# Rank weights on 128 partitions, and PSUM as two rings of four banks, in a gated cross-attention and FFN block

### Which function is being tuned?

```
x = x + tanh(g_xattn) * xattn(layernorm(x), ctx)
x = x + tanh(g_ffn)   * ffn(layernorm(x))

xattn: kv     = rope(ctx)                                   # 64 columns
       per head h of 16:
       q_big  = (xn @ Wq[h].T) @ w_kc_q[h]                  # 256 -> 128 -> 192
       q_r    = q_big @ W_qr[h]                             # 192 -> 64
       k_r    = kv @ W_kr[h]                                # 64 -> 64
       ctx_c  = softmax(q_r @ k_r.T) @ kv
       out   += ctx_c @ w_kc_kv[h].T @ Wo[h]

ffn:   thought = layernorm(x)[last row] @ agg_w + b
       4 times: thought += gelu(layernorm(thought) @ d1 + b) @ d2 + b
       out     = layernorm(x + sigmoid(x @ gate_w + b) * (thought @ bc_w + b))
```

### What does the change do?

The two parts are independent of each other in the code.

1. The rank weights are laid out anew by the host. For each pair of heads `rank` holds 640 floats on 128 partitions: rank columns 0 to 127 of w_kc_q for both heads (2 x 128), their columns 128 to 191 (the even head on partitions 0 to 63, the odd head on 64 to 127, 128 floats), and W_qr in four pieces of 64, of which the two for the last 64 columns are filled with zeros on the other head's partitions. One DMA for each group brings both. `wkr` holds W_kr for a pair on 128 partitions as a block of two, zero outside its two blocks. So `qrT` has two parts of 128 rows in place of two of 96, with as many matmuls, one ACT copy takes all 128 partitions of the result, the copy by DVE is gone, and `qk` has 4 matmuls of 128 columns for a group in place of 8 of 64.
2. PSUM is two rings of four banks: `max_ring` (`qk`, `smax`, `qrT`, `st`) on banks 0 to 3, `rest_ring` (all else) on 4 to 7. All of `SLOTS` has new numbers.

```diff
-JQ = DCQ // 2
+RANK = 3 * P + 4 * R
...
     "sp": {
-        "load_consts": (1,),
-        "load_wkcqT": (2, 4, 8, 9),
+        "load_consts": (0,),
+        "load_rank": (2, 4, 6, 12),
...
 RINGS = {
-    "max_ring": ("qk", "smax"),
-    "score_ring": ("qrT", "st"),
-    "ctx_ring": ("foldB", "pv"),
-    "misc_ring": ("kvT", "xT", "foldA", "gq", "shiftT", "ctxT", "out", "yT", "gate", "thoughtT", "agg",
+    "max_ring": ("qk", "smax", "qrT", "st"),
+    "rest_ring": ("foldB", "pv", "kvT", "xT", "foldA", "gq", "shiftT", "ctxT", "out", "yT", "gate", "thoughtT", "agg",
                   "up", "down", "downT", "bc", "bc_rows"),
 }
+
+RING_BANKS = {"max_ring": (0, 1, 2, 3), "rest_ring": (4, 5, 6, 7)}
...
+                if name == "load_wkr":
+                    sp.dma_start(wkr[:, :, :], t["wkr"]).then_inc(wkr_in, 16)
+                if name == "load_rank":
+                    ps2 = slice(HG // 2 * e[1], HG // 2 * (e[1] + 1))
+                    sp.dma_start(rank[:, ps2, :], t["rank"][:, ps2, :]).then_inc(rank_in[e[1]], 16)
...
                 if name == "qrT":
                     filled(act, e)
-                    act.activation(qrT_cols(e[1], 1), bank(e)[upper, 0:HG // 2 * P].rearrange("p (i k) -> p i k", k=P),
-                                   ACT.Copy).then_inc(qrT_odd_copied, 1)
+                    act.activation(qrT[:, e[1] % 2, :], bank(e)[:, 0:HG // 2 * P], ACT.Copy
+                                   ).then_inc(free[place[e]], 1)
...
-                if name == "qrT":
-                    dve.wait_ge(qrT_odd_copied, e[1] + 1)
-                    filled(dve, e)
-                    dve.tensor_copy(qrT_cols(e[1], 0), bank(e)[lower, 0:HG // 2 * P].rearrange("p (i k) -> p i k", k=P)
-                                    ).then_inc(free[place[e]], 1)
...
+                    pe.wait_ge(rank_in[g], 16)
+                    for i in range(HG // 2):
+                        w = rank[:, HG // 2 * g + i, :]
+                        for part in range(2):
                             for odd in range(2):
+                                keys = w[:, P:2 * P] if part else w[:, 2 * P * odd:2 * P * odd + P]
+                                queries = w[:, 3 * P + R * (2 * part + odd):3 * P + R * (2 * part + odd + 1)]
+                                ins = pe.matmul(bank(e)[64 * odd:64 * odd + 64, i * P:(i + 1) * P], queries, keys,
+                                                start=(part == 0), stop=(part == 1))
...
+                    for i in range(HG // 2):
                         for k in (0, 64):
+                            ins = pe.matmul(bank(e)[k:k + 64, 2 * i * DC:2 * (i + 1) * DC],
+                                            qrT[:, g % 2, i * P + k:i * P + k + 64],
+                                            wkr[:, HG // 2 * g + i, :], start=True, stop=True)
```

More of the change, by code:

```diff
@@ L51 @@
     "pe": {
[L52 to L61, removed]
@@ L76 @@
[L76 to L80, removed]
+        "kvT": (0, 5),
+        "qrT": (1, 2, 7, 13),
+        "qk": (3, 4, 10, 15),
+        "foldA": (8, 9, 14, 19),
+        "foldB": (24, 25, 41, 42),
+        "xT": (6, 23, 53, 112),
+        "gq": (11, 12, 21, 22, 30, 31, 36, 37, 88, 89, 92, 100, 168, 169, 172, 175),
+        "smax": (16, 17, 18, 20, 26, 27, 28, 29, 32, 33, 34, 38, 39, 47, 50, 51, 54, 55, 56, 58, 63, 68, 69, 71, 77,
+            78, 81, 82, 83, 85, 86, 87, 107, 109, 118, 120, 121, 123, 124, 125, 138, 139, 144, 145, 150, 153, 154, 155,
+            173, 174, 179, 180, 183, 189, 194, 195, 201, 202, 208, 209, 210, 214, 217, 218),
@@ L81 @@
+        "down": (133, 164, 190, 216),
+        "downT": (136, 167, 193, 219),
+        "bc": (230,),
+        "bc_rows": (234, 235, 236),
+        "keep": (275,),
     },
     "dve": {
[L83 to L90, removed]
@@ L91 @@
-        "smax": (25, 26, 27, 29, 33, 34, 36, 37, 40, 41, 42, 43, 47, 48, 49, 50, 57, 58, 60, 61, 63, 64, 66, 67, 68,
[4 rows of a table removed]
[L96 to L111, removed]
+        "kvT": (4, 6),
+        "foldA": (7, 9, 19, 21),
+        "foldB": (28, 29, 48, 49),
@@ new lines @@
+        "x_stats": (0, 1, 8, 10, 11, 12, 16, 17),
+        "x_norm": (2, 3, 13, 18, 39, 45, 51, 52),
+        "xT": (5, 27, 50, 99),
+        "gq": (14, 15, 25, 26, 34, 37, 42, 43, 79, 80, 82, 91, 144, 146, 149, 151),
+        "smax": (20, 22, 23, 24, 30, 31, 32, 33, 35, 36, 38, 40, 41, 44, 46, 47, 54, 55, 56, 57, 58, 62, 63, 64, 67,
[4 rows of a table added]
+        "ctxT": (65, 66, 95, 96, 121, 122, 138, 142, 173, 174, 195, 196, 217, 218, 225, 230),
+        "out_rest": (72, 103, 135, 154, 180, 206, 226, 233),
+        "y_stats": (73, 104, 136, 155, 181, 208, 227, 234),
@@ L112 @@
+        "f_norm": (199, 200, 207, 215, 223, 237, 242, 243),
     },
     "act": {
[L114 to L122, removed]
[3 rows of a table removed]
-        "ctxT": (40, 43, 61, 62, 70, 72, 89, 93, 108, 110, 123, 125, 135, 143, 144, 145),
@@ L127 @@
-        "yT": (63, 79, 103, 119, 132, 136, 146, 147),
-        "gate": (82, 105, 130, 131, 137, 142, 148, 149),
-        "up": (66, 73, 91, 101),
-        "bc_rows": (115, 116, 118),
+        "g_tanh": (11,),
+        "kvT": (0, 5),
+        "qrT": (1, 2, 7, 14),
+        "qk": (3, 4, 10, 16),
+        "foldA": (8, 9, 15, 17),
+        "foldB": (21, 22, 29, 36),
+        "xT": (6, 20, 38, 67),
+        "gq": (12, 13, 18, 19, 23, 24, 26, 27, 51, 52, 54, 58, 89, 91, 94, 95),
+        "shiftT": (25, 39, 50, 57, 79, 85, 112, 115),
[3 rows of a table added]
@@ L316, in gated_cross_attention_ffn @@
         rope_t = sb("rope_t", [P, NB // 2, LB, DC], F32, stage)
-        wkrT = sb("wkrT", [R, H * DC], F32, stage)
-        wqr = sb("wqr", [JQ, H, 2, R], F32, stage)
-        wkcqT = sb("wkcqT", [JQ, H, 2, P], F32, stage)
-        qrT = sb("qrT", [R, 2, HG * P], F32, stage)
+        wkr = sb("wkr", [P, H // 2, 2 * DC], F32, stage)
+        rank = sb("rank", [P, H // 2, RANK], F32, stage)
+        qrT = sb("qrT", [P, 2, HG // 2 * P], F32, stage)
         qk = sb("qk", [P, 2, HG * DC], F32, stage)
```

143 lines of the change are left out of this document (73 added, 70 removed), and 24 rows, old and new, of the table SLOTS.

### What does the profiler show before the change?

One profiled execution on the slowest core, in us unless ns is written; L12 is line 12 of the kernel. 1 busy time (PEld: TensorE's weight loads), 2 busy tenths in 40 slices (PEclk: granted clock), 3 DMA queues, 4 the chain that ended last, 5 costly groups with the idle time before them and its releaser, 6 DMA issues.

```text
span 211.4 us, 6214 instructions
## 1 busy us (share of the span) xinstructions
PE 193.6 (92%) x2533; PEld 169.7 (80%) x2533; DVE 169.2 (80%) x399; ACT 96.6 (46%) x177; POOL 71.9 (34%) x151
## 2 busy tenths in 40 slices
...
GB/s 172 229 250 337 416 416 238 102 5 99 3 199 105 0 5 102 51 3 3 33 72 3 28 75 5 3 0 3 5 172 31 2 3 51 0 44 13 25 25 50
DMA packets 10499, 17.85 MB, mean 84 GB/s; under 512 B 1052, under 2 KB 6436, under 8 KB 9960
## 3 DMA queue, kind: packets, MB, share of 16 engines
...
## 4 chain that ended last, share of the span: by engine, by line
PE 57%; DVE 20%; POOL 8%; DMA 5%; issue 5%; ACT 2%; SPq 1%; POOLq 0%; DVEq 0%; ACTq 0%
PE ps L1032 9%; PE ps L1019 7%; PE ps L1000 6%; PE ps L1021 6%; PE ps L900 4%; DMA wqr<-in_wqr 4%; PE ps L901 4%; PE ps L902 4%; PE ps L936 4%; DVE row_max L749 3%; DVE bn L675 2%; PE ps L1121 2%; PE ps L1110 2%; PE ps L1081 2%; PE ps L1042 2%
## 5 line engine op out<-in xcount | busy, mean ns | idle before, releaser
L638 ACT ACTIVATE probs<-ps 128x512 f32<-128x512 f32 x64 | 36.2, 596 | 33.8 <-PE ps L1021 32.9
L749 DVE TENSOR_REDUCE row_max<-ps 128x2 f32<-128x512 f32 x64 | 41.7, 681 | 5.6 <-PE ps L1000 5.1
L556 POOL TENSOR_SCALAR var_eps<-mean_var 128x1 f32<-128x1 f32 (+1 forms) x29 | 7.3, 251 | 114.0 <-DVE mean_var L676 113.4
L1032 PEld LDWEIGHTS ps<-kv,probs 128*64 128x64 f32 x1024 | 31.2, 137 | 3.0 <-issue 2.0
L1032 PE MATMUL ps<-kv,probs 128*64 128x65 f32 x1024 | 33.6, 223 | 0.0
L1019 PE MATMUL ps<-q_hi,kv_lo 128*128 128x512 f32 x64 | 28.3, 443 | 0.2 <-DMA q_hi<-shift 0.2
L1021 PE MATMUL ps<-q_split,kv_hi 128*128 128x512 f32 x64 | 25.5, 398 | 0.0
L1000 PE MATMUL ps<-kv_hi,q_split 128*128 128x256 f32 x128 | 24.9, 300 | 0.4 <-DVE q_split L743 0.4
L1000 PEld LDWEIGHTS ps<-kv_hi,q_split 128*128 128x128 f32 x128 | 19.1, 189 | 3.9 <-issue 1.9
L900 PE MATMUL ps<-xT_lo,A_hi 128*128 128x256 f32 x64 | 18.9, 295 | 0.1
L900 PE MATMUL ps<-B_lo,ctxT_hi 128*128 128x256 f32 x64 | 18.5, 289 | 0.0
(11 more groups left out here) (133 smaller groups left out, 405.7 us busy)
## 6 DMA issues: line engine op xcount, KB each, us to landing
...
wq<-in_wq SPq DMA_DIRECT2D x4, 512.0 KB, 12.5
...
w_rest<-in_d_w SPq DMA_DIRECT2D x2, 1024.0 KB, 12.8
...
x<-in_x SPq DMA_DIRECT2D x2, 256.0 KB, 10.3
```

The lines of the kernel that those rows point to most:

```text
L638: act.activation(probs[:, n % PROBS_BUFS, lb, :], bank(e), ACT.Exp).then_inc(free[place[e]], 1)
L749: dve.reduce_max(row_max[:, s % 2, 2 * j:2 * j + 2], bank(e).rearrange("p (h l) -> p h l", h=2), AX.X).then_inc(free[place[e]], 1)
L1032: ins = pe.matmul(bank(e)[q:q + 64, hh * (DC + 1):(hh + 1) * (DC + 1)], probs[:, n % PROBS_BUFS, lb, hh * P + q:hh * P + q + 64], kv1[:, k ...
```

### What were the times without the change?

| | us |
|---|---|
| median of 3 runs (lowest to highest) | 212.63 (212.58 to 213.01) |
| the profiled execution, its own time | 213.38 |
| span of its trace, first to last instruction | 211.4 |
| mean granted TensorE clock (share of full) | 0.949 |

### What was expected?

Slow loads and half clock bound the start, full PE (with DVE nearly full) the middle, the last units' DVE steps the end. 213.38 - 7.5 - 0.6 - 1.0 = 204.3, less 0.75: 203.5 us, range 198.5 to 208.5.

### Did it help?

Run time went down by 4.5%.

The changed kernel takes 202.66 us (median of 4 runs, 202.54 to 204.10), before in the same session 212.61 (212.18 to 213.01): ratio 0.955, 95% interval 0.950 to 0.960. The forecast was 203.5. The profiled execution of after took 202.55 us, with a span of 200.7. Some executions of a kernel take over 1.5% longer than its fastest: the ratios leave these out, the medians and ranges do not, and the only profile of `packed_old_orders` (210.89 us) is such a one.

A forecast was written before the change was run, and what follows sets the result against it.

The forecast's parts named there:

- The start: Loads and steps up to the last `q_lo` of the first two units: -7.5 us, ends -4.5 and -9.
- orders, rings and the end: Part 2's new orders and four-bank rings -0.6 us, and the steps behind `bc` -1.0 (0 to -3).
- the formula: Landing time of a load: 2.6 us + (MB queued up to and with it) / 0.41 + 2.3 us.
- still filling: Argument against (b): the first window's 278 GB/s has a DMA share of 0.86, so the queue is not yet full.
- rival (b): The start gives less: new tiles move at 0.24 MB/us, first `wq` near 19.6, time 208; chance 0.15.
- The walk: Steps through the start: first `A_lo` ends at 16.5, 8.5 us earlier; last `q_lo` at 31.6, 8.2 earlier.
- The clock at the start: A fall to half clock could double `foldA` and the first `gq`: 0 to 2.5 us, taken as 0.7.
- The middle: Rings and orders from 50 to 110 us: -0.6, near nothing, since PE leaves only 0.5 us idle there.
- These nearly cancel: Behind `bc`: some 6 us of DVE steps moved ahead, against `bc` later by about 7 us of PE's work.
- The signs I named: Windows from 2 to 16 us at 380 GB/s or more, `qrT` at 7 to 8, `A_lo` 15.5 to 18, `q_lo` 31 to 34.
- (d): Slower: `wkckv` lands so late that PE stands at `foldB`; at 0.24 MB/us the kernel takes 221; chance 0.03.
- the two signs of being wrong: `A_lo` early but `bc` on DVE not near 154, or the gap from `bc` to the last `fin` still 54 us.

The follow-up runs named there:

- packed_old_orders: Loads, `qrT` and `qk` of the changed kernel with the orders and four rings of two banks of before: 209.05 us, ratio 0.983 against before.
- one_load_96: Against part 2 alone, `wkcqT` and `wqr` side by side in one 96-partition tile, one DMA per group, rows of 6 KB: 211.15 us.
- rank_halves: Against the changed kernel, each 128-partition rank tile loaded by two DMAs in place of one, rows of 2.5 KB: 203.37 us.
- part 2 alone: Orders and two rings of four banks of the changed kernel, with before's rank weights on 96 and 64 partitions: 209.64 us, ratio 0.986 against before.
- part 1 alone: The same run as packed_old_orders: new rank weights with the orders and rings of before, 209.05 us, ratio 0.983 against before.
- the ring of three: Against the changed kernel, three banks in place of four in the ring of `pv`, `gq`, `ctxT` and the rest: 216.24 us, ratio 1.020 against before.

### Why was the prediction right, and where not?

**The total** was 0.8 us off, and that is partly luck: two terms erred in opposite directions. The start was put at -7.5 and gave about -5.0; orders, rings and the end were put at -1.6 and gave -5.6 in their profile.

**The loads.** "Tiles of 96 and 64 partitions are the slow kind" is shown by `one_load_96` against `rank_halves`. What I took from it was too much: the formula began at 2.6 us with 0.41 MB/us, and the first 6 us gave 0.24 with the new tiles too. The one row against me, the 278 GB/s of the first window, I had called "still filling"; rival (b) read it rightly for these 6 us. (Its own sum was off: it counted all 3.15 MB of weights ahead of the first `wq`, where the list has 2.5 MB, so it should have had `wq` near 18.3 and a time near 207, inside its range.) So the first `qrT` started at 8.4 and not 7.6, and `wkr` landed at 12.8 and not 11.1.

From 8 to 22 us the rate was 390 to 421 GB/s. The limit of about 358 GB/s for a core that the Trainium skill gives (DMA: Bandwidth & Descriptors, section Where 436 GB/s comes from) does not hold here, with one core at work; my going by the trace was right.

**The walk.** A term was missing in it: PE takes its list in order. `qk` waited for `wkr`, and behind it stood the second `kvT` and `xT`, which had their data. The first `A_lo` ended at 18.3 (forecast 16.5), the last `q_lo` at 32.95 (31.6). The start gave 6.9 at that point (forecast 8.2 before the clock), and 5.0 at the end (part 2 alone against after); by part 1 alone, 4.9 down to `bc`. The term of -7.5 was too large by some 2.5, within its ends.

**The clock at the start.** I took 0.7 for a chance that it falls. It stayed full in one profile of after and fell for 3.5 us in the other, which had the first `A_lo` 1.3 us later.

**The middle.** I bounded the rings by PE's 0.5 us of idle time from 50 to 110. That step was wrong as an argument, though the number was near. Busy time of PE holds stalls, since a matmul counts as busy until its pipelined end, as these rows of the timeline of after show (start, duration):

```profile
62.06 0.28 PE L885 MATMUL ps<-B_hi,ctxT_hi 128*128 128x256 f32 x1
62.18 0.28 PE L886 MATMUL ps<-B_hi,ctxT_lo 128*128 128x256 f32 x1
62.30 0.28 PE L884 MATMUL ps<-B_lo,ctxT_hi 128*128 128x256 f32 x1
```

They start 0.12 us apart and last 0.28. If I count the matmuls of each kind in a window and weigh each with the interval between two starts where they stand back to back, I get PE's work, an estimate good to about 2 us: from 32 to 110 us, 72 of 78 us before, 73 after, 66 with the ring of three; from 110 to 160, 48 of 50, 47.5 and 45. So before had little slack in the middle, and the new order little to win; but it can lose much there if a ring is too short.

**The end.** "These nearly cancel" was the wrong step. That `bc` comes later by 7 us of PE's work was right: 7.0 in part 2 alone. But from `bc` to the last `fin` the new orders take 41.3 us (part 2 alone) in place of 53.9, so part 2 is worth -5.6 us in its profile, where I had -0.6 and -1.0. I had counted DVE's steps moved ahead, 6 us. What counts behind 160 us is how well PE is filled: by the same estimate before did 37 us of work in the 44 up to its last matmul, after 30 in 33. So by this estimate the loss was 7 us and is 3. No experiment moved the steps behind `bc` alone, so that this is the cause is argued from the profiles and not shown.

**What stays open** is how the parts add up. By the medians part 1 alone gives 3.2 us, part 2 alone 2.6, and both together 10.0. In the profiles it is 2.4, 5.6 and 10.7; that of part 1 alone has the 7 us of half clock, and its run (210.89) was the slowest of its four, that of part 2 alone (207.69) the fastest. The other three runs of part 2 alone had a mean clock of 0.944 to 0.952, those of after 0.968 to 0.984: late data leave PE gaps, and I take it that the clock then costs more, but no run shows this by itself.

**The signs I named.** `A_lo` at 18.3 is just outside 15.5 to 18, the first `qrT` at 8.4 outside 7 to 8, the last `q_lo` inside 31 to 34, the windows from 8 us on at 390 or more but not those from 2. `foldB` never waited for a DMA, so (d) did not begin. Of the two signs of being wrong one came: `A_lo` was early and `bc` was not, at 156.2 in place of 154, later than the 154.9 of before. I had said that `bc` should be early in spite of the 7 us of work moved ahead of it. The start gave 5.7 us there (`bc` of part 2 alone against after), and the moved work took 7.0. The gap behind `bc` was not 54 but 42, and that saved the total.
